# One outer tap of the last batch's convolution on VectorE instead of TensorE, conv parts issued by tiles of 128 tokens, all places of the schedule new

### What is the reference?

```python
h = einsum('bhid,oi,od->bho', x, weighted_sum, weight)      # x: (4, 512, 256, 4), h: (4, 512, 256)
h = concatenate([h, txt], axis=1)                           # (4, 589, 256): 512 + 77 tokens
xn = layernorm(h)
hid = relu(xn @ gate_w1 + gate_b1)                          # 256 -> 64
gate = sigmoid(hid @ gate_w2 + gate_b2)                     # 64 -> 32
glob = gate * (xn @ U_w) * cumsum(xn @ V_w, axis=1)         # 32 channels, sum along the tokens
t = xpad[:, :-2] * conv_w[:, 0] + xpad[:, 1:-1] * conv_w[:, 1] + xpad[:, 2:] * conv_w[:, 2]   # xpad: xn, padded by one token
h = h + t + glob @ out_w + out_b
y = layernorm(h)                                            # then a product in 8-bit integers
q, s = round(y / s), absmax(y) / 127 per token              # the same for rhs, by columns
out = h + (q @ q_rhs) * s * s_rhs
```

### What was edited?

For batch 3, TensorE adds only tap 2 by a diagonal matmul (`TAPS_HERE`); tap 0 is added by VectorE into `convT`, as for the other batches. `local` works on one tile of 128 tokens, with places of its own for the first (`conv`) and the second (`conv1`), and for batch 3 waits only for the groups that its tile reads. The places of nearly all blocks are others, the seven filler matmuls (`WARM_AT`) sit at 1028 where they sat at 1038, and some waits are stricter (`xc_ready` beside `h2_ready`). The bookkeeping of the loads (`PLAIN`, `CHIP`, `ring`, `x_slot`) is rewritten and comes to the same split of groups: 0 exact, 1 and 2 split on the chip, 3 to 7 split by DMA.

```diff
 GROUP_AT = dict(
-    stats=(2, 6, 13, 23, 31, 40, 50, 57),
+    stats=(2, 6, 13, 20, 32, 41, 52, 59),
-    turn=(209, 353, 433, 577, 705, 833, 1009, 1017),
+    turn=(209, 338, 497, 561, 721, 820, 1009, 1016),
-    hidden=(241, 371, 497, 625, 755, 865, 1014, 1020),
+    hidden=(273, 385, 502, 593, 770, 865, 1014, 1018),
-    sums=(10, 15, 27, 32, 44, 49, 60, 64),
-    gates=(-1, 385, -1, 642, -1, 897, -1, 1023),
+    sums=(9, 16, 23, 31, 44, 50, 62, 66),
+    gates=(-1, 401, -1, 625, -1, 882, -1, 1023),
-    high=(24, 25, 47, 48, 69, 72, 88, 89),
-    low=(18, 19, 36, 37, 54, 56, 67, 71),
-    mid=(8, 17, 32, 38, 59, 67, 75, 84),
-    tap0=(8, 16, 26, 30, 46, 51),
-    tap2=(9, 17, 28, 35, 47, 52),
+    high=(24, 25, 46, 47, 70, 71, 89, 91),
+    low=(17, 19, 34, 35, 53, 55, 69, 72),
+    mid=(8, 18, 34, 38, 60, 63, 78, 83),
+    tap0=(7, 14, 26, 28, 46, 49, 64, 65),
+    tap2=(11, 15, 27, 30, 47, 51),
...
 ITEM_AT = dict(
-    conv=(449, 450, 593, 721, 723, 817, 1011, 1015, 1021, 1026, 1028, 1033),
-    mix=(451, 465, 594, 722, 724, 818, 1012, 1016, 1024, 1027, 1030, 1035),
-    stats=(20, 21, 29, 38, 39, 45, 58, 63, 65, 69, 73, 77),
+    conv=(466, 498, 594, 689, 722, 818, 948, 1011, 1017, 1022, 1026, 1032),
+    conv1=(465, 499, -1, 626, 705, -1, 947, 1012, -1, 1024, 1025, -1),
+    mix=(467, 500, 595, 691, 723, 819, 949, 1013, 1021, 1027, 1030, 1034),
+    stats=(18, 21, 29, 36, 40, 48, 56, 61, 68, 71, 75, 79),
-    turn=(609, 641, 753, 898, 1010, 1018, 1025, 1029, 1032, 1036, 1039, 1042),
+    turn=(596, 692, 769, 881, 945, 1015, 1019, 1031, 1033, 1036, 1037, 1041),
-    product=(643, 754, 945, 1013, 1019, 1022, 1031, 1034, 1037, 1040, 1041, 1043),
-    out=(33, 41, 53, 59, 62, 68, 74, 76, 78, 80, 81, 82),
+    product=(690, 753, 817, 946, 1010, 1020, 1029, 1035, 1038, 1039, 1040, 1042),
+    out=(37, 43, 45, 58, 63, 67, 76, 77, 80, 82, 83, 84),
...
-WARM_AT = {1038: 7}
+WARM_AT = {1028: 7}
...
+    TAPS_HERE = (2,)
+    TAPS_DVE = len(TAPS_HERE) < 2
...
+    def ranges_of(b):
+        return GLOB_RANGES if b == B - 1 and not TAPS_DVE else RANGES
...
             def put_txt(b):
-                act.wait_ge(h2_ready, j if b < B - 2 else j - 1 if b < B - 1 else LAST - 1)
+                read = j if b < B - 2 else j - 1 if b < B - 1 else LAST - 1
+                act.wait_ge(h2_ready, read)
+                act.wait_ge(xc_ready, read)
...
             def conv_mid(g):
-                lo, hi = RANGES[half]
+                lo, hi = ranges_of(b)[half]
...
                 for g in groups(place, "tap0"):
-                    if g < TAPS_ON_PE:
+                    if g < TAPS_ON_PE or 0 not in TAPS_HERE:
                         conv_tap(g, 0)
...
-            def local(j):
+            def local(j, t):
                 b, i, nt, rows = item(j)
-                taps_here = HALVES * b >= TAPS_ON_PE
-                if taps_here:
-                    pe.wait_ge(conv_start, CB * GROUPS)
+                at = i * PAIR + t * P
+                if b == B - 1:
+
+                    if at + P + 1 <= PAIR:
+                        own = GROUPS - HALVES + 1
+                    else:
+                        own = GROUPS
+                        pe.wait_ge(xnT_ready, GROUPS)
+                    if TAPS_DVE:
+                        pe.wait_ge(conv_tap0, CB * own)
+                    else:
+                        pe.wait_ge(conv_start, CB * (own if at + P > PAIR else GROUPS - HALVES + 1))
+                    if i == HALVES:
+                        pe.wait_ge(txt_xnT, 2)
                     pe.wait_ge(diag_ready, 1)
...
+                for c in range(CB):
+                    part = h_item(j)[0:rows, t, c * P:(c + 1) * P]
+                    nc.tensor.matmul(part, convT[:, b % 2, c, at:at + rows], ident[:, :], start=False, stop=False,
+                                     is_transpose=True, skip_group_check=True)
+                    if b == B - 1:
+                        for tap in TAPS_HERE:
+                            nc.tensor.matmul(part, xnT[:, c, b, at + tap:at + tap + rows], tap_diag[:, c, tap // 2, :],
+                                             start=False, stop=False, skip_group_check=True)
...
                 if place in WARM_AT:
                     pe.wait_ge(xnT_ready, GROUPS)
+                    pe.wait_ge(gate_ready, B)
                     keep_warm(xt_ps[:, 0:P], WARM_AT[place])
...
                 for j in items(place, "conv"):
-                    local(j)
+                    local(j, 0)
+                for j in items(place, "conv1"):
+                    local(j, 1)
```

More of the change, by code:

```diff
@@ new lines @@
+    rstd=(0, 4, 8, 14, 24, 33, 43, 48),
+    norm=(5, 14, 23, 33, 48, 59, 73, 79),
+    turn=(209, 338, 497, 561, 721, 820, 1009, 1016),
+    move=(7, 17, 28, 36, 51, 61, 76, 82),
+    hidden=(273, 385, 502, 593, 770, 865, 1014, 1018),
+    relu=(11, 20, 32, 40, 62, 66, 80, 84),
+    sums=(9, 16, 23, 31, 44, 50, 62, 66),
+    gates=(-1, 401, -1, 625, -1, 882, -1, 1023),
+    sigmoid=(-1, 22, -1, 43, -1, 69, -1, 86),
+    gated=(-1, 10, -1, 23, -1, 41, -1, 54),
+    high=(24, 25, 46, 47, 70, 71, 89, 91),
@@ L53 @@
+    low=(17, 19, 34, 35, 53, 55, 69, 72),
+    mid=(8, 18, 34, 38, 60, 63, 78, 83),
+    tap0=(7, 14, 26, 28, 46, 49, 64, 65),
+    tap2=(11, 15, 27, 30, 47, 51),
+    chip_high0=(-1, 1, 4),
+    chip_high1=(-1, 2, 6),
+    chip_low0=(-1, 1, 5),
+    chip_low1=(-1, 3, 8),
+    cast=(-1, -1, -1, 1, 3, 7, 13, 22),
+    negate0=(-1, -1, -1, 10, 15, 26, 39, 53),
+    add0=(-1, -1, -1, 5, 9, 15, 20, 31),
+    negate1=(-1, -1, -1, 12, 21, 30, 44, 56),
+    add1=(-1, -1, -1, 6, 11, 17, 27, 35),
 )
 ITEM_AT = dict(
-    put=(-1, -1, 33, -1, -1, 57, -1, -1, 82, -1, -1, 94),
@@ L65 @@
-    lscale=(19, 26, 38, 43, 45, 53, 57, 59, 60, 63, 69, 71),
-    turn=(609, 641, 753, 898, 1010, 1018, 1025, 1029, 1032, 1036, 1039, 1042),
-    ints=(41, 51, 64, 70, 74, 80, 87, 93, 95, 99, 102, 103),
-    product=(643, 754, 945, 1013, 1019, 1022, 1031, 1034, 1037, 1040, 1041, 1043),
-    out=(33, 41, 53, 59, 62, 68, 74, 76, 78, 80, 81, 82),
-    fin=(28, 33, 42, 47, 50, 55, 65, 67),
-)
-TXT_AT = dict(turn=337, hidden=354, gates=369, stats=4, uv=12, norm=10, move=13, relu=16, sigmoid=18, rstd=2)
@@ L74 @@
-RHS_AT = dict(turn=370, low=0, round=11, out=14, fold=22, fold_low=55, high=0, fold_high=63)
+    put=(-1, -1, 37, -1, -1, 57, -1, -1, 77, -1, -1, 88),
+    conv=(466, 498, 594, 689, 722, 818, 948, 1011, 1017, 1022, 1026, 1032),
+    conv1=(465, 499, -1, 626, 705, -1, 947, 1012, -1, 1024, 1025, -1),
+    mix=(467, 500, 595, 691, 723, 819, 949, 1013, 1021, 1027, 1030, 1034),
+    stats=(18, 21, 29, 36, 40, 48, 56, 61, 68, 71, 75, 79),
+    rstd=(12, 21, 26, 32, 36, 44, 47, 51, 55, 57, 67, 70),
+    centre=(27, 31, 42, 50, 54, 65, 75, 85, 92, 93, 97, 101),
@@ new lines @@
+    keep=(29, 35, 41, 52, 55, 64, 74, 87, 95, 96, 100, 104),
+    scale=(22, 24, 33, 39, 42, 54, 60, 70, 73, 74, 78, 81),
+    round=(16, 19, 30, 37, 39, 45, 50, 56, 59, 62, 65, 69),
+    lscale=(18, 25, 28, 40, 42, 46, 52, 60, 61, 63, 68, 71),
+    turn=(596, 692, 769, 881, 945, 1015, 1019, 1031, 1033, 1036, 1037, 1041),
+    ints=(45, 49, 58, 68, 72, 81, 90, 94, 98, 99, 102, 103),
+    product=(690, 753, 817, 946, 1010, 1020, 1029, 1035, 1038, 1039, 1040, 1042),
+    out=(37, 43, 45, 58, 63, 67, 76, 77, 80, 82, 83, 84),
@@ L75 @@
+    fin=(29, 34, 38, 49, 53, 58, 64, 66),
+)
+TXT_AT = dict(turn=305, hidden=337, gates=369, stats=4, uv=12, norm=9, move=13, relu=16, sigmoid=19, rstd=2)
+RHS_AT = dict(turn=501, low=0, round=10, out=25, fold=38, fold_low=57, high=0, fold_high=67)
 DIAG_AT = 3
-WARM_AT = {1038: 7}
+WARM_AT = {1028: 7}
 FIN_ON_DVE = 8
 ACC_TWO = 7
-PLAIN = 1
-BY_DMA = 3
+PLAIN = (0,)
+CHIP = (1, 2)
+FIRST_AFTER = 2
 RING = 3
@@ L269, in early_fusion_kernel @@
         LOADS = [(0, 1, 2, 4, 6, KC), (0, KC // 2, KC)] + [(0, KC // 2, KC)] * (GROUPS - 2)
-        x_loaded = [[sem(f"x_loaded{g}_{n}") for n in range(len(LOADS[g]) - 1)] for g in range(BY_DMA)]
+        WHOLE = sorted(PLAIN + CHIP)
+        SPLIT = [g for g in range(GROUPS) if g not in PLAIN]
+        BY_DMA = [g for g in SPLIT if g not in CHIP]
+        x_loaded = {g: [sem(f"x_loaded{g}_{n}") for n in range(len(LOADS[g]) - 1)] for g in WHOLE}
         ws_loaded = [sem(f"ws_loaded{c}") for c in range(CB)]
@@ L355, in early_fusion_kernel, with x_slot, ring, wait_ring @@
         fin_dve = sem("fin_dve")
+        def x_slot(g):
+            return WHOLE.index(g) % X_SLOTS
+        def ring(g):
+            return SPLIT.index(g) % RING
+        def wait_ring(eng, g):
+            if SPLIT.index(g) >= RING:
+                eng.wait_ge(tok_done, SPLIT[SPLIT.index(g) - RING] + 1)
         def load_x(eng, g, n):
             k = slice(LOADS[g][n], LOADS[g][n + 1])
+            if WHOLE.index(g) >= X_SLOTS:
+                eng.wait_ge(tok_done, WHOLE[WHOLE.index(g) - X_SLOTS] + 1)
             src = x[g - 1, :, k, :] if g else x0[k, :, :].rearrange("k p t -> p k t")
```

(68 more changed lines are left out.)

14 lines of the change are left out of this document (removed).

### Where does the old version spend its time?

The page is one execution under the profiler, slowest core; times in us unless marked ns, Lnnn a source line. Parts: engine busy times, 40 slices in busy tenths (PEclk is TensorE's granted clock), DMA queues, the critical chain, the costliest instruction groups (busy, mean ns, idle before and its releaser), DMA issues.

```text
span 97.5 us, 2095 instructions
## 1 busy us (share of the span) xinstructions
PE 89.4 (92%) x682; PEld 82.5 (85%) x682; DVE 79.8 (82%) x217; ACT 75.5 (77%) x151; POOL 60.6 (62%) x105
## 2 busy tenths in 40 slices
PE   5999979999999999299999999999999799999960
PEld 5988789999859998299999999999999469879940
DVE  4282997799599999992989599999999999899680
ACT  1407966999898979984899999786689999898520
POOL 3000035985273747964279999981866896999930
PEclk9999999999999999999999999999999999999999
DMA  2999996599899999999979899982000033010374
GB/s 51 292 311 347 275 244 256 135 319 303 171 200 192 193 240 232 208 235 326 227 188 303 165 215 240 236 159 57 8 30 3 3 108 114 0 36 0 108 231 157
DMA packets 8137, 17.35 MB, mean 178 GB/s; under 512 B 855, under 2 KB 4799, under 8 KB 8127
## 3 DMA queue, kind: packets, MB, share of 16 engines
q0 software_dynamic: 2880, 10.49, 47.5%
q1 hardware_dynamic: 4815, 6.47, 21.4%
q10 hardware_dynamic: 432, 0.27, 1.3%
HBM read 14.81 MB, written 2.41 MB: 177 GB/s over the span
## 4 chain that ended last, share of the span: by engine, by line
PE 57%; DVE 19%; DMA 9%; issue 5%; POOL 4%; ACT 2%; POOLq 0%; DVEq 0%; ACTq 0%
DMA x_low<-x_dram 9%; PE h_ps L923 8%; PE h_ps L927 7%; PE h_ps L925 7%; PE h_ps L907 7%; DVE convT L798 5%; PE h_ps L1018 5%; DVE stats L717 4%; PE uvg_ps L989 3%; PE h_ps L1014 3%; PE acc_ps L1074 2%; PE xt_ps L973 2%; PE uvg_ps L1067 2%; PE xt_ps L1074 2%; DVE amax L828 2%
## 5 line engine op out<-in xcount | busy, mean ns | idle before, releaser
L923 PE MATMUL h_ps<-w_high,x_high 128*128 128x256 f32 x112 | 33.7, 301 | 2.4 <-DMA x_low<-x_dram 1.8
L927 PE MATMUL h_ps<-w_high,x_low 128*128 128x256 f32 x112 | 31.3, 279 | 0.0
L925 PE MATMUL h_ps<-w_low,x_high 128*128 128x256 f32 x112 | 31.3, 279 | 0.0
L409 POOL TENSOR_TENSOR rstd<-mv,exponent 128x2 f32<-128x2 f32 (+2 forms) x21 | 18.6, 916 | 16.0 <-DVE mv L720 16.0
L923 PEld LDWEIGHTS h_ps<-w_high,x_high 128*128 128x128 f32 x112 | 21.1, 188 | 3.3 <-ACT x_sb L653 2.1
L925 PEld LDWEIGHTS h_ps<-w_low,x_high 128*128 128x128 f32 x112 | 21.1, 188 | 0.2
L927 PEld LDWEIGHTS h_ps<-w_high,x_low 128*128 128x128 f32 x112 | 21.1, 188 | 0.0
L717 DVE BATCH_NORM_STATS2 stats<-h_ps 128x6 f32<-128x256 f32 (+1 forms) x36 | 13.8, 419 | 3.6 <-PE h_ps L1027 2.9
L798 DVE SCALAR_TENSOR_TENSOR convT<-xnT,conv_minus,convT 128x255 f32<-128x255 f32 (+1 forms) x24 | 13.3, 605 | 0.1
L445 POOL DMA_DIRECT2D x_low<-x_dram x10 | 9.1, 935 | 5.4 <-ACT x_low L541 5.4
L541 ACT ACTIVATE x_low<-x_high 128x1024 fp32r<-128x1024 f32 x10 | 10.6, 1062 | 0.7 <-DMA x_high<-x_dram 0.6
(11 more groups left out here) (121 smaller groups left out, 189.6 us busy)
## 6 DMA issues: line engine op xcount, KB each, us to landing
x_high<-x_dram POOLq DMA_DIRECT2D x10, 512.0 KB, 5.6
x_low<-x_dram POOLq DMA_DIRECT2D x10, 512.0 KB, 7.8
x_sb<-x_dram SPq DMA_DIRECT2D x4, 512.0 KB, 9.2
out_dram<-fin SPq DMA_DIRECT2D x8, 256.0 KB
x_sb<-x_dram SPq DMA_DIRECT2D x3, 256.0 KB, 4.2
par_sb<-par_dram SPq DMA_DIRECT2D x1, 325.0 KB, 8.8
txt_sb<-txt_dram SPq DMA_DIRECT2D x1, 308.0 KB
out_dram<-fin SPq DMA_DIRECT2D x4, 77.0 KB
```

Source lines behind the costliest of these rows:

```text
L409: nc.gpsimd.tensor_tensor(out_ap, var_ap, exponent[0:out_ap.shape[0], 0:out_ap.shape[1]], ALU.pow).then_inc(done, 1)
L923: nc.tensor.matmul(h_of(g)[:, t, :], x_high[:, g % RING, kc, at], w_high[:, kc, :], start=(kc == 0 and t == 0), stop=False, skip_group_che ...
L925: nc.tensor.matmul(h_of(g)[:, t, :], x_high[:, g % RING, kc, at], w_low[:, kc, :], start=False, stop=False, skip_group_check=True)
L927: last = nc.tensor.matmul(h_of(g)[:, t, :], x_low[:, g % RING, kc, at], w_high[:, kc, :], start=False, stop=(kc == KC - 1), skip_group_che ...
```

### What were the times without the change?

| | |
|---|---|
| time, median of 3 runs | 98.95 us (98.14 to 99.02) |
| span of the profiled execution | 97.5 us |
| TensorE busy (682 matmul records) | 89.4 us, 92% |
| VectorE busy | 79.8 us, 82% |
| ScalarE busy | 75.5 us, 77% |
| GpSimd busy | 60.6 us, 62% |
| chain that ended last | PE 57%, DVE 19%, DMA 9%, issue 5%, POOL 4%, ACT 2% |
| DMA over the span | 17.35 MB, mean 178 GB/s |

### What happened to the run time?

Slower: a run takes 5.7% more time than it did.

The changed kernel takes 105.31 us (median of 4 runs, 103.60 to 106.69) against 98.98 us (98.14 to 99.81) of the kernel before: a ratio of 1.057, 95% interval 1.045 to 1.068. It is slower, and lies beyond the upper end of the range that was forecast. (Ratios are taken over the undisturbed runs of each kernel alone, for the changed one 103.60 and 104.80 us and not the profiled run of 105.82 us, so they differ a little from the quotient of two medians.)

The account below looks back on a forecast made before the run. The prediction took TensorE to bound the last 17 us, with VectorE close behind. From 98.95 us it took off 2.2 saved on TensorE and added 1.1 given back: 97.8 us, range 96.1 to 100.1 in 8 cases of 10.

Parts of the forecast that it names:

- saving of 2.2 us on TensorE: Batch 3's convolution on TensorE: one tap fewer in ten channel blocks, 10 x 0.22 = 2.2 us, all on the chain of waits.
- half of it given back: Last items on TensorE: shorter convolutions reach a wait sooner, so 1.1 us of the 2.2 us saved turns into waiting.
- The step that failed: Order around group 7: item 6's convolution ahead of the last token products leaves less behind group 7; no size given.
- this wait, for item 10: TensorE's mix of item 10, at 86.10, just after VectorE made group 7's low part of the global term at 85.27.
- The other side: VectorE is the true limit from 57 us on, TensorE only waits longer: 100.5 us; slower by over 1% had chance 0.27.
- VectorE's own 2.4 us: Four added VectorE tap operations, two for each half, cost about 2.4 us; on the slower side some 0.9 us hidden.

### Why was the prediction wrong?

The prediction was 97.8 us, faster, from a saving of 2.2 us on TensorE with half of it given back; measured were 105.31 us, slower by 5.7% [4.5, 6.8].

**The main cause is the new order of the blocks.** With all places as before, and both taps on TensorE, the changed code takes 98.23 us, 0.999 [0.995, 1.003] of the kernel before; with the new places and both taps on TensorE it takes 105.56 us, 1.063 [1.053, 1.072]. The new order opens two holes on TensorE, 2.02 us before the gates of batch 2 and 1.83 us before item 10's turn, and about the end of each the granted clock falls to half, 1.2 GHz, for 3.4 us. The first: VectorE makes group 4's four tap operations, 4.23 us in all, ahead of item 5's statistics, ScalarE's copy of item 5 waits 2.41 us for them, and the relu that TensorE needs stands behind the copy. (One of the four took 2.47 us where 0.48 is usual; that is 2.0 us, as long as the hole, so the order might have left little of it with that operation at its usual length. No run separates the two.) The second: TensorE waits for item 10's rounding with two products ready behind that turn. With both mended (item 5's statistics earlier on VectorE, the two products earlier on TensorE) the kernel took 101.93 us. By the medians that is 3.4 of the 6.3 us lost, though its slowest run, 102.37 us, is only 1.2 us below the fastest of the changed kernel, 103.60; the traces have 2.3 us less between the last products of groups 5 and 7, and 1.4 us less behind them. Either alone gained less by the medians, 103.68 and 104.48 us.

**The step that failed** is the one on the new order. The prediction said that it "lets group 7 come later and leaves less behind it", and gave that no price in the sum. It has the largest price of all: from the last matmul of group 5's token product to that of group 7's TensorE took 20.7 us where it had taken 15.2, and the stretch behind it did not get shorter but longer, 27.0 us for 25.0. The 5.5 us can be read off TensorE's timeline: 2.0 are the hole, 1.7 the half clock (the 96 token matmuls of the stretch take 13.5 us for 11.9; with fillers in the hole 1.4 us came back), 1.35 are the blocks moved ahead of group 7's last product (item 4's turn, item 3's product, item 6's convolution and mix), and 0.5 are small losses at the other blocks. Nor did it leave less behind: the mix of item 9 started 10.8 us behind group 7's last token matmul in the new order and 10.7 us in the old one, for it needs group 7's global term, which was ready no sooner; so the blocks taken out of that stretch shortened nothing.

**A full clock was taken for granted.** The kernel before had one in all 40 slices, even behind its only long stop, 1.76 us near 40 us. The sum had no term for a stop of TensorE nor for what it costs beyond itself. In the changed kernel token matmuls step by 0.21 us for 0.12 behind the first hole.

**The 2.2 us off TensorE are real and worth nothing.** A block of the convolution fell from 0.56 to 0.33 us, so ten blocks save 2.3 us. But with both repairs the kernel takes 101.93 us with the tap on VectorE and 101.58 us with both taps on TensorE. The mix of item 9 then starts at 84.84 us behind a wait of 0.89 us, or at 85.37 us without one: both reach the global term. The prediction named this wait, for item 10, and counted half of the saving as lost; as far as the two times can tell, it is all of it.

**The other side** was forecast at 100.5 us, by VectorE's own 2.4 us. In the changed kernel the four tap operations took 2.84 us, and the tap alone in the old places did cost: 102.42 us, ratio 1.040 [1.033, 1.047]. But the time was lost on TensorE: it stopped for 3.17 us in the middle of item 9's convolution until VectorE had made group 7's tap, and then ran at half clock. That cost does not add to that of the new places, where the taps on either engine give the same time.

**What stays open** is the rest of the loss, about 3 us with both repairs made. The trace has it between the last products of groups 5 and 7, 18.4 us for 15.2, with 25.6 us behind them for 25.0. Of the 3.2 us, 1.75 are the blocks moved ahead of group 7's last product, with a wait of 0.16 us among them, 0.9 a wait for item 3's rounding, behind an operation of GpSimd that took 3.43 us, and 0.5 small losses. What an order would take that is the new one but for those blocks was not measured: putting them back behind the last token product took 1.8 us off that stretch and cost 3.6 us behind it (104.35 us in all), as it also delayed the turns of groups 6 and 7.

### What carries over to other kernels?

Where several engines issue in a fixed order and TensorE is nearly always busy, cost a new order by its holes on TensorE as well as by the work that it moves: look for an engine that waits for one thing with something else, wanted sooner, behind it, and add the half clock that may follow. Work put ahead of the group on which the end hangs delays all that follows, and work taken off one engine in front of a wait for another saves nothing; ask first when the next operand is there. And time a new order and an exchange of work apart: four kernels, one for each pair, gave here 0.999, 1.040, 1.063 and 1.057.

### What did the runs show of the hardware?

A tap of VectorE that usually takes 0.48 us can take 2.47 us. The changed kernel has it at 62.88 us, the third of four taps that took 4.23 us together, while GpSimd worked without a pause:

```profile
62.79 1.16 POOL L509 TENSOR_SCALAR v<-xc,qmul 128x256 int16<-128x256 f32 x2
63.73 0.89 POOL L521 TENSOR_TENSOR fin<-tmp,x_sb 77x256 f32<-77x256 f32 x1
64.44 1.23 POOL L509 TENSOR_SCALAR v<-xc,qmul 128x256 int16<-128x256 f32 x2
```

The same was in the kernel before with 1.44 us for one tap at 63.7 us. With item 5's statistics moved ahead it hit another operation in its place:

```profile
67.22 1.58 DVE L871 SCALAR_TENSOR_TENSOR us_txt<-sum_txt,csum,u_txt 32x77 f32<-32x77 f32 x1
```

That one takes 0.29 us elsewhere. All of these read two operands from SBUF, and GpSimd's operations read SBUF as well. It goes the other way too: beside six taps in a row, none of them over 0.56 us, GpSimd's `rstd` took 3.43 us where most of its kind take 0.5 to 1.1. The Trainium skill, "SBUF — State Buffer", section "Who interferes with whom", has a VectorE instruction with two SBUF inputs contend with a GpSimd instruction that reads SBUF, over a port pair that is locked for one of them at a time. The traces fit that, and in the first case the delay of 2.0 us lasts over several GpSimd instructions in a row. That it is this port was not tested by a run of its own.

In each of three traces a stop of TensorE of 2.0 us before the gates of batch 2 was followed by half clock for 3.4 us (the changed kernel, the one with the taps back on TensorE, and the one with the products moved alone). The stops of 0.9 and 1.83 us that stand 0.4 us apart near the end went with half clock for 3.4 us in two traces and for 6.8 us in two others, and one of 3.17 us with 6.8 us. Stops of 0.9 us by themselves were followed by none, nor was the one of 1.76 us in the kernel before, which shows 1.00 from 39 to 50 us. The Trainium skill, "TensorE: Matmul & The Clock Gate", Part 1, has half rate as the state of rest that activity lifts. The traces agree: the clock is 0.50 only about the long stops named here and at the end, behind TensorE's last matmul, and behind the first hole it rose again at 71.6 us with TensorE busy throughout.
